# A graph network layer pair: input pieces of 112 rows, and the first sort's slots in two column groups

## The diff under test

The edge lists and x are loaded as the first 112 rows and the rest. The sources get a semaphore of their own, and VectorE waits for that alone before the count; the other lists are waited for behind it. The fill of the first sorted list has its own semaphore, is issued ahead of x, and is the only fill that GpSimd waits for. Slots and rows of the first sort are computed for columns 0 to 63 and then for the other 327, each with its own signal; the running sum's last column becomes the base of the second group.

```diff
+EVEN = 112
+SLOT_GROUPS = (slice(0, 64), slice(64, EC))
...
+def scatter_records(pool, to, row, record, s_scat, begin, end, s_rows=None, groups=()):
+    starts = [g.start for g in groups]
     for n, t in enumerate(range(begin, end)):
         run = n // RUN
+        if t in starts:
+            pool.wait_ge(s_rows, starts.index(t) + 1)
         if run >= 2 and n % RUN == 0:
             pool.wait_ge(s_scat[run % 2], 16 * RUN * (run // 2))
         pool.indirect_dma_start(
...
         def _(sp):
             sp.wait_ge(s_none, 3)
-            for t, s in ((src, a["src"]), (dst, a["dst"]), (wgt, a["edge_weight"])):
-                sp.dma_start(t[0:P - 1, :], s[0:(P - 1) * EC].rearrange("(p c) -> p c", p=P - 1)).then_inc(s_edges, 16)
-                sp.dma_start(t[P - 1:P, 0:ELAST], s[(P - 1) * EC:NE].rearrange("(p c) -> p c", p=1)).then_inc(s_edges, 16)
-            sp.dma_start(k["x"][:], a["x"].rearrange("(p t) d -> p t d", p=NP)).then_inc(s_x, 16)
+            for t, s, sem in ((src, a["src"], s_src), (dst, a["dst"], s_edges), (wgt, a["edge_weight"], s_edges)):
+                whole_rows = s[0:(P - 1) * EC].rearrange("(p c) -> p c", p=P - 1)
+                sp.dma_start(t[0:EVEN, :], whole_rows[0:EVEN, :]).then_inc(sem, 16)
+                sp.dma_start(t[EVEN:P - 1, :], whole_rows[EVEN:, :]).then_inc(sem, 16)
+                sp.dma_start(t[P - 1:P, 0:ELAST], s[(P - 1) * EC:NE].rearrange("(p c) -> p c", p=1)).then_inc(sem, 16)
+            sp.wait_ge(s_list, 1)
+            sp.dma_start(k["sorted0"][0:P * G0_TILES, :].rearrange("(p t) f -> p (t f)", p=P), pad[:]).then_inc(s_fill0, 16)
+            x_rows = a["x"].rearrange("(p t) d -> p t d", p=NP)
+            sp.dma_start(k["x"][0:EVEN], x_rows[0:EVEN]).then_inc(s_x, 16)
+            sp.dma_start(k["x"][EVEN:NP], x_rows[EVEN:NP]).then_inc(s_x, 16)
...
-            sp.wait_ge(s_pad, 4)
-            sp.dma_start(k["sorted0"][0:P * G0_TILES, :].rearrange("(p t) f -> p (t f)", p=P), pad[:]).then_inc(s_fill, 16)
+            sp.wait_ge(s_pad, 2)
+            sp.wait_ge(s_list, 2)
...
-            pool.wait_ge(s_rows, 1)
-            pool.wait_ge(s_fill, 64)
-            scatter_records(pool, k["sorted0"], row0, record0, s_scat, 0, EC)
+            pool.wait_ge(s_fill0, 16)
+            scatter_records(pool, k["sorted0"], row0, record0, s_scat, 0, EC, s_rows, SLOT_GROUPS)
...
-            dve.wait_ge(s_edges, 96)
+            o.done(nc.vector.memset(record0[:], 0.0))
             dve.wait_ge(s_const, 8)
...
+            dve.wait_ge(s_src, 48)
             o.done(nc.vector.tensor_copy(key[:], src[:]))
-            o.done(nc.vector.memset(record0[:], 0.0))
...
-            o.done(nc.vector.tensor_copy(record0[:, :, 0], dst[:]))
-            o.done(nc.vector.tensor_copy(record0[:, :, 1], whole[:]))
-            o.done(nc.vector.tensor_copy(record0[:, :, 2], wgt[:]))
             with dve.Fori(0, G0_BINS // RB) as b:
                 o.enter(b, RB)
                 rank_count_bins(o, bin_of0[:], cnt, mask, k["iota"], b * RB, RB)
                 o.leave(G0_BINS // RB)
             o.settle()
             dve.sem_inc(s_cnt, 1)
+            dve.wait_ge(s_edges, 96)
+            o.done(nc.vector.tensor_copy(record0[:, :, 0], dst[:]))
+            o.done(nc.vector.tensor_copy(record0[:, :, 1], whole[:]))
+            o.done(nc.vector.tensor_copy(record0[:, :, 2], wgt[:]))
             dve.wait_ge(s_base, 1)
...
-            with dve.Fori(0, G0_BINS // RB) as b:
-                o.enter(b, 3 * RB)
-                rank_slots_bins(o, slot[:], bin_of0[:], first, mask, running, ones[:], k["iota"], b * RB, RB)
-                o.leave(G0_BINS // RB)
-            o.settle()
-            sorted_rows(o, running[:, 0], whole[:], rest[:], slot[:], G0_TILES)
-            nc.vector.tensor_copy(row0[:], running[:, 0]).then_inc(s_rows, 1)
+            for g in SLOT_GROUPS:
+                with dve.Fori(0, G0_BINS // RB) as b:
+                    o.enter(b, 3 * RB + 1)
+                    rank_slots_bins(o, slot[:, g], bin_of0[:, g], first, mask[:, :, g], running[:, :, g], ones[:, g], k["iota"], b * RB, RB)
+                    o.done(nc.vector.tensor_copy(first[:, bass.ds(b * RB, RB)], running[:, :, g.stop - 1]))
+                    o.leave(G0_BINS // RB)
+                o.settle()
+                sorted_rows(o, running[:, 0, g], whole[:, g], rest[:, g], slot[:, g], G0_TILES)
+                nc.vector.tensor_copy(row0[:, g], running[:, 0, g]).then_inc(s_rows, 1)
...
-            dve.wait_ge(s_x, 16)
+            dve.wait_ge(s_x, 32)
```

More of the change, by code:

```diff
@@ L227, in keep_transposed @@
     act.activation(flat[:, 4 * DC * NP:], ps[:, 2, 0:DC * NP], ACT.Copy).then_inc(sem, 1)
-def scatter_records(pool, to, row, record, s_scat, begin, end):
+def scatter_records(pool, to, row, record, s_scat, begin, end, s_rows=None, groups=()):
+    starts = [g.start for g in groups]
     for n, t in enumerate(range(begin, end)):
         run = n // RUN
+        if t in starts:
+            pool.wait_ge(s_rows, starts.index(t) + 1)
         if run >= 2 and n % RUN == 0:
@@ L361, in stage_project0 @@
         s_x = m.sem("x")
+        s_src = m.sem("edge_sources")
         s_edges = m.sem("edges")
@@ L364, in stage_project0 @@
         s_pad = m.sem("pad_tile")
+        s_list = m.sem("empty_lists")
+        s_fill0 = m.sem("first_list_filled")
         s_fill = m.sem("filled")
@@ L435, in _ @@
             sp.wait_ge(s_tab, 16 * TN + 16)
-            sp.wait_ge(s_fill, 64)
+            sp.wait_ge(s_fill, 48)
         @block.gpsimd
@@ L532, in _ @@
             for tile, fields in ((pad, 4), (pad1, 2)):
-                nc.vector.memset(tile[:].rearrange("p (t f) -> p t f", f=fields)[:, :, 1:2], -1.0).then_inc(s_pad, 1)
+                nc.vector.memset(tile[:].rearrange("p (t f) -> p t f", f=fields)[:, :, 1:2], -1.0).then_inc(s_list, 1)
             o.done(nc.vector.memset(k["eps5"][:], LN_EPS))
             o.done(nc.vector.memset(ones[:], 1.0))
-            dve.wait_ge(s_edges, 96)
+            o.done(nc.vector.memset(record0[:], 0.0))
             dve.wait_ge(s_const, 8)
+            o.done(nc.vector.tensor_scalar(slot[:, ELAST:], k["iota"][:, 0:EC - ELAST], float(P), float(P * G0_TILES + P - 1), ALU.mult, ALU.add))
+            dve.wait_ge(s_src, 48)
             o.done(nc.vector.tensor_copy(key[:], src[:]))
-            o.done(nc.vector.memset(record0[:], 0.0))
             o.settle()
@@ L543, in _ @@
             o.done(nc.vector.scalar_tensor_tensor(bin_of0[:], whole[:], -NOWHERE, rest[:], ALU.mult, ALU.max))
-            o.done(nc.vector.tensor_scalar(slot[:, ELAST:], k["iota"][:, 0:EC - ELAST], float(P), float(P * G0_TILES + P - 1), ALU.mult, ALU.add))
-            o.done(nc.vector.tensor_copy(record0[:, :, 0], dst[:]))
-            o.done(nc.vector.tensor_copy(record0[:, :, 1], whole[:]))
-            o.done(nc.vector.tensor_copy(record0[:, :, 2], wgt[:]))
             with dve.Fori(0, G0_BINS // RB) as b:
@@ L703, in _ @@
             turn_starts(nc, pe, start, ps_vf, ps_qk, reached, k["ident"], k["one"], G0_BINS, G0_N + 8, s_col, s_row, 0)
-            pe.wait_ge(s_pad, 4)
+            pe.wait_ge(s_pad, 2)
             pe.wait_ge(s_w, 16 * 10)
```

## What the kernel has to compute

```python
def _L0_gnn_ref(x, idx, elem, Ws, bs, aw, ab):
    feats = jnp.einsum('nd,hdo->hno', x, Ws) + bs[:, None, :]
    ...
    src, dst = (idx[0], idx[1])
    score = a_s[:, src] + a_d[:, dst] + aw_e[:, None] * elem[None, :] + ab[:, None]
    w = jnp.exp(-jax.nn.relu(score / 20.0))
    seg = lambda vals: jax.ops.segment_sum(vals, src, num_segments=N)
    pooled = jax.vmap(lambda wi, fi: seg(wi[:, None] * fi))(w, feats[:, dst])
    out = pooled / jax.vmap(lambda wi: seg(wi))(w)[:, :, None]
    ...

edge_index = jnp.stack([src, dst])
xn = _layernorm(x, axis=-1)
x = x + _L0_gnn_ref(xn, edge_index, edge_weight, ...) + _L0_mix_ref(xn[None], ...)[0]
x = x + _L0_ffn_ref(_layernorm(x, axis=-1)[None], ...)[0]
# the second layer, of the same build, follows
```

## The kernel as it stood

| | us |
|---|---|
| median of the runs | 3174.46 |
| span of the profiled execution | 3163.5 |
| PE busy, whole span | 1683.1 |
| VectorE (DVE) busy | 1885.3 |
| GpSimd (POOL) busy | 1822.0 |
| the 391 scatters of the first sort, busy | 404.2 |
| idle time before them by their issue | 122.4 |

### One profiled run, no edit

The page is one execution under the profiler, slowest core; times in us unless marked ns, Lnnn a source line. Parts: engine busy times, 40 slices in busy tenths (PEclk is TensorE's granted clock), DMA queues, the critical chain, the costliest instruction groups (busy, mean ns, idle before and its releaser), DMA issues. The chain is left out here.

```text
span 3163.5 us, 53056 instructions
## 1 busy us (share of the span) xinstructions
PE 1683.1 (53%) x12473; PEld 1233.8 (39%) x12474; DVE 1885.3 (60%) x5563; ACT 816.7 (26%) x2575; POOL 1822.0 (58%) x1835
## 2 busy tenths in 40 slices
PE   0387544046666665409996078533444444321697
PEld 0154333035444443406664056422443334321465
DVE  6776799177777776402221922686777777665422
ACT  0144110024444442103332133001333333221232
POOL 0577777757777775677741477507777777710000
PEclk9998666568888875559998588765566656655899
DMA  3200000053333345053333200007444444842100
GB/s 111 97 22 18 2 1 2 2 194 106 106 103 106 106 102 54 1 204 82 86 85 104 60 18 17 11 0 139 105 104 106 105 105 104 86 40 81 30 16 24
DMA packets 169828, 225.16 MB, mean 71 GB/s; under 512 B 77729, under 2 KB 129096, under 8 KB 169639
## 3 DMA queue, kind: packets, MB, share of 16 engines
q0 software_dynamic: 74752, 140.02, 20.3%
q1 hardware_dynamic: 95012, 84.45, 9.2%
HBM read 185.16 MB, written 39.18 MB: 71 GB/s over the span
## 5 line engine op out<-in xcount | busy, mean ns | idle before, releaser
L2120 POOL DMA_INDIRECT e_rows<-mid_table,e_rec x488 | 487.8, 1000 | 258.1 <-issue 137.4
L237 POOL DMA_INDIRECT mid_sorted<-p_record,p_row x391 | 404.2, 1034 | 224.8 <-issue 122.4
L863 POOL DMA_INDIRECT e_rows<-mid_table,e_rec x448 | 433.9, 969 | 157.8 <-issue 99.0
L237 POOL DMA_INDIRECT mid_sorted<-keep_record,keep_row x391 | 396.6, 1014 | 145.9 <-issue 122.8
L1023 PE MATMUL e_ps_A<-e_rows,e_hot 128*125 128x260 f32 x896 | 329.8, 503 | 0.0
L2376 PE MATMUL e_ps_mT<-keep_ident,e_marked 128*128 128x128 f32 x488 | 118.3, 424 | 198.9 <-DVE e_marked L2144 198.9
L1023 PEld LDWEIGHTS e_ps_A<-e_rows,e_hot 128*125 128x125 f32 x896 | 202.2, 250 | 28.1
L2338 ACT ACTIVATE e_acc<-e_state 128x66 f32 x488 | 126.1, 258 | 259.3 <-ACT e_acc L2338 217.0
L1008 PE MATMUL e_ps_T<-e_identb,e_hot 128*125 128x128 bf16 x454 | 89.5, 289 | 191.4 <-DVE e_hot L884 190.2
L1384 DVE COPY x_hidden<-x_ps_h 128x512 f32<-128x512 f32 x64 | 44.2, 691 | 230.3 <-PE x_ps_h L1413 230.3
L2376 PEld LDWEIGHTS e_ps_mT<-keep_ident,e_marked 128*128 128x128 f32 x488 | 95.7, 223 | 203.4 <-issue 203.4
(11 more groups left out here) (520 smaller groups left out, 4078.6 us busy)
## 6 DMA issues: line engine op xcount, KB each, us to landing
e_rows<-mid_table,e_rec POOLq DMA_INDIRECT x936
mid_expert_in<-p_zrow SPq DMA_DIRECT2D x1, 8192.0 KB
w<-in_L_ffn_w SPq DMA_DIRECT2D x16, 512.0 KB
x_w<-in_L_ffn_w SPq DMA_DIRECT2D x16, 512.0 KB
x_xs<-mid_expert_in SPq DMA_DIRECT2D x64, 128.0 KB
x_b<-in_L_ffn_b SPq DMA_DIRECT2D x64, 128.0 KB
mid_expert_out<-x_y SPq DMA_DIRECT2D x64, 128.0 KB
mid_sorted<-p_record,p_row POOLq DMA_INDIRECT x391
```

The lines of the kernel that those rows point to most:

```text
L237: pool.indirect_dma_start(out=to, out_offset=bass.IndirectOffsetOnAxis(ap=row[:, t:t + 1].bitcast(U32), axis=0), in_=record[:, t, :], in_o ...
L863: pool.indirect_dma_start(out=rows[:, s % RING * 2 + j, :], out_offset=None, in_=k["table"], in_offset=bass.IndirectOffsetOnAxis(ap=rec[:, ...
L2120: pool.indirect_dma_start(out=rows[:, j, q, :], out_offset=None, in_=k["table1"], in_offset=bass.IndirectOffsetOnAxis(ap=rec[:, i * TG + q ...
```

## Timing with the edit

The kernel now needs 1.5% less time.

The changed kernel takes 3127.72 us (median of 4, 3125.34 to 3130.38) against 3174.76 us for the kernel before (median of 4). The ratio is 0.985, with a 95% interval of 0.9836 to 0.9864. That is 47.0 us less; 42 were forecast. The traced execution after has a span of 3123.6 us, 39.9 less than the traced execution before.

A forecast was written before the change was run, and what follows sets the result against it. GpSimd's 391 scatters were taken to bound the first stage. They start 53 us earlier, less slower pace and 3 to 5 us for fills: 42 us net, 3174.5 − 42 = 3132 us, 8 in 10 between 3115 and 3148.

The forecast's parts named there:

- What sets the end: First stage: GpSimd's 391 scatters set its end by their start and pace; VectorE has 68 us to spare.
- 557 were forecast: First stage: VectorE ends near 557 us, with some 368 scatters out by then; 23 more end the stage.
- The first scatter's time: First sort on GpSimd: the first scatter starts near 52 us instead of 105.48, 53 us earlier.
- VectorE's start: Start of kernel: VectorE begins on the sources alone, estimated to land at 8 to 11 us; about 20 us gained.
- 7 us of scans and 14 of other work: From bases to first scatter: scans take 7 us instead of 24; masks, copies and waits some 14 instead of 29.
- The 3 us for copying the record fields later: VectorE before the bases: copying the record fields behind the count gains about 3 us more.
- a slower pace of the scatters beside VectorE: First stage: scatters beside the second column group's work go at 1.43 us; the stage ends at 586 us instead of 632.
- 3 to 5 to the bulk fills: First scatters: the bulk fills now overlap them and may hold them 3 to 5 us.
- The strongest way to slower: Scatters queue behind the 8 MB zero fill and stay slow beside the sort: about 3182 us; slower given 0.02.

## Review

### Why the prediction was right

**What sets the end.** The forecast said that the 391 scatters of the first sort set the end of the first stage and that VectorE has time to spare. Right: the last scatter moved from 631.1 to 589.8 us, the next stage's first load of the sorted records with it by the same 41.3 us, and VectorE was through at 549 us (557 were forecast).

**The main cause.** The kernel is faster because the scatters start at 52.35 us instead of 105.48. Two locks held them, and both had to open. The first was VectorE's rows. With the change made whole but for the column groups, the scatters started at 80.7 us and the kernel gained 24.7 us; the two groups bring them to 52. The second lock was the bulk fills, which GpSimd waited for. With the groups put alone into the kernel before, rows were ready at 77 us, the scatters still waited until 103 us for a fill, and the ratio was 1.0006. With early sources and groups but whole loads and the wait for all fills, they started at 98.5 us and 4.6 us were gained. The forecast worked out only the first lock: it named the fills as traffic, not as what the start would wait for next. As far as its reasons go, that part came out by luck. The change opens the second lock too, and in two ways: whole loads with the wait for the first fill alone gave a ratio of 0.986, the 112-row pieces with the wait for all fills 0.988, both together 0.985.

**The first scatter's time.** Forecast near 52 us, measured 52.35, but the parts missed by more, in opposite directions. VectorE's start gained 22.7 us, not about 20, since the sources were there before VectorE was free at 7.41. From the bases' scan to the first scatter 7 us of scans and 14 of other work were forecast, 21 in all; 25.5 were measured, of which the running sums were 6.6 (five batches of 1.32), so the masks, copies and waits took 19. The forecast's own terms add up to about 50.5 us, not 52. That it met the start within half a us is in part luck. The 3 us for copying the record fields later measured 2.9 from VectorE's start to the bases' scan, but not by the copies alone: clearing the record tile, 1.36 us, also moved ahead of the wait for the sources, and the copies now fill the time in which VectorE had waited for the bases (1.26 us).

**What was lost on the way.** The forecast let 42 of 53 us arrive: 7 were to be lost to a slower pace of the scatters beside VectorE, and 3 to 5 to the bulk fills, a size that no row gave. At the stage's end 41.3 arrived, but by two errors that cancel, which is luck. The fills cost nothing that shows: with the edge lists and x loaded whole, 30 scatters took 42.13 us under 265 GB/s of fills, and in the changed kernel, where the fills are over near 59 us, 42.10 us. The pace cost more than was forecast: the 390 intervals from the first scatter to the last took 537.5 us against 525.6, so 11.8 us were lost and not 7. Of these, 3.3 lie in the first 30 scatters, which now run beside the second column group (42.1 us; 38.8 before, and 38.5 with one group). The other 8.5 gather behind the first 200 scatters, from about 315 us on, beside the running sums of the second sort. There the kernel before differs from itself by 3.4 us between two traces, so how much of the 8.5 belongs to the change stays open.

**Which work slows a scatter.** Grouped by the VectorE operation that covers most of it, in the stretches of the two sorts, a scatter after the change is busy for 1.33 us beside a running sum (75 of them), 1.14 beside a masked copy (58) and 0.99 beside a mask or other single-input scalar step (39). In the trace before these were 1.28, 1.09 and 0.97. The Trainium skill, SBUF — State Buffer, in "Who interferes with whom", says that a VectorE instruction with two SBUF inputs contends with a GpSimd instruction that reads SBUF. The trace agrees as to VectorE's side: the running sum and the masked copy read two or more tiles, the mask reads one tile beside its column. Whether GpSimd reads SBUF while it issues a scatter is not shown here, and that a shared port is the cause was not tried by itself.

**The size.** Forecast 3132 us, measured 3127.7. The 41.3 us at the stage's end are what the traces show. The 5.7 us up to the measured 47.0 are not found in the changed stage: eight traces, of seven kernels, spread by 15.6 us behind it (2517.4 to 2533.0 us). The kernel before had medians of 3174.76, 3167.76 and 3169.47 us in three sets of runs, and went from 3160 to 3172 us within one. The changed kernel itself was timed in the first set alone; with its lists and x loaded whole, it gained 43.1 us in the second. The best reading of the 5.7 us is variation between executions and sets; it was not tied to one cause.

**The strongest way to slower** was that scatters queue behind the 8 MB fill. With the lists and x loaded whole they ran right beside it, 30 in 40 us from 58 to 98 us, at the pace of the changed kernel. It falls.

### What to carry to other kernels

A wait on several things names only the last of them: before moving the releaser forward, find when the others are due, for the next one may stand a few us behind it (here the fills let the scatters start at 103 us, and the rows at 105). Let each consumer wait for what it reads, not for the whole batch of loads or fills. With GpSimd waiting for the first fill alone, loading the lists and x whole moved the next stage's load by 2.8 us; with GpSimd waiting for all four fills, it cost the kernel 32 us (3164.89 against 3132.55). Cut the head of a long producer short when a steady consumer behind it sets the end: doing the first 64 of 391 columns apart cost VectorE 18 us more in the sort, all of it off the path.

### What the runs showed of the hardware

Loads of 127 rows ran at 21 GB/s on a DMA share of 0.06, and with pieces of 112 rows and the rest the first 5 us ran at 101 GB/s with a share of 0.45. The Trainium skill, DMA: Bandwidth & Descriptors, in "Why a DMA increments its semaphore by 16 and not by 1", says that the number of engines is the largest up to 16 that divides the slowest dimension of both sides, so that 127 partitions go to one. The trace agrees: 0.06 is about one sixteenth.

An indirect scatter of 128 small records took 1.26 us from start to start where nothing disturbed it, 0.96 us busy and 0.30 us idle by its issue. Under 265 GB/s of bulk stores 30 of them took 42.13 us, and 42.10 with those stores nearly gone. Beside VectorE's running sums one scatter was busy for up to 0.6 us longer (1.55 us at 53.89, against 0.96 at 589.82, when VectorE was through).
